# Layer-1 attention with unsplit fp32 softmax weights on TensorE's column quarters, and expert rows scattered straight to the output

**Trace summary.** The page is one execution under the profiler, slowest core; times in us unless marked ns, Lnnn a source line. Parts: engine busy times, 40 slices in busy tenths (PEclk is TensorE's granted clock), DMA queues, the critical chain, the costliest instruction groups (busy, mean ns, idle before and its releaser), DMA issues. The chain is left out here.

```text
span 2031.4 us, 48649 instructions
## 1 busy us (share of the span) xinstructions
PE 1473.7 (73%) x15966; PEld 1038.8 (51%) x15967; DVE 1319.3 (65%) x3033; ACT 971.2 (48%) x2015; POOL 647.1 (32%) x624
## 2 busy tenths in 40 slices
PE   6995888788887878564526518888988886888810
PEld 3552444344443443453405417878978886566610
DVE  6874887878987885676316646877787882344411
ACT  4662665655655655221326605655565673343400
POOL 5551000000000000342750015656566784000056
PEclk9996998989998988555657857888798997999965
DMA  4777322322322320000324554445454512111123
GB/s 116 194 177 223 65 60 45 70 44 60 70 45 60 63 52 8 7 0 10 109 98 170 205 85 79 80 75 92 68 92 80 91 29 87 43 47 46 42 76 97
DMA packets 122335, 160.51 MB, mean 79 GB/s; under 512 B 29008, under 2 KB 99408, under 8 KB 116944
## 3 DMA queue, kind: packets, MB, share of 16 engines
q1 hardware_dynamic: 118096, 150.09, 31.9%
q0 software_dynamic: 4096, 8.40, 1.4%
HBM read 86.84 MB, written 66.06 MB: 75 GB/s over the span
## 5 line engine op out<-in xcount | busy, mean ns | idle before, releaser
L699 ACT ACTIVATE BIG<-psST 128x512 f32<-128x512 f32 (+1 forms) x768 | 362.1, 523 | 278.1 <-PE psST L666 276.9
L722 DVE TENSOR_REDUCE NM<-psS 128x1 f32<-128x512 f32 (+3 forms) x1024 | 428.8, 471 | 99.4 <-PE psS L642 93.0
L1298 POOL TENSOR_TENSOR HX<-HX 128x512 f16<-128x512 f32 x256 | 302.4, 1186 | 197.3 <-ACT HX L1409 196.9
L1404 ACT ACTIVATE HX<-psST 128x512 f32<-128x512 f32 x256 | 152.9, 597 | 235.6 <-PE psST L1337 234.0
L633 PE MATMUL psS<-BIG 48*128 48x512 bf16 (+3 forms) x1024 | 157.6, 321 | 121.2 <-DVE NM L722 90.5
L1453 DVE TENSOR_REDUCE NM<-psS 128x4 f32<-128x512 f32 x256 | 174.4, 683 | 108.2 <-PE psS L1320 107.5
L610 POOL TENSOR_TENSOR BIG<-BIG 128x128 f32<-128x128 f32 x64 | 26.1, 408 | 576.2 <-DVE BIG L740 576.2
L1352 PE MATMUL psO<-HX,VG 128*128 128x128 f16 x2048 | 175.0, 234 | 37.7 <-DVE HX L1462 36.7
L679 PE MATMUL psO<-BIG 128*32 128x512 f32 (+3 forms) x2048 | 189.5, 466 | 0.0
L633 PEld LDWEIGHTS psS<-BIG 48*128 48x128 bf16 x1024 | 50.6, 95 | 246.4 <-DVE NM L722 202.7
L660 PE MATMUL psST<-BIG 50*128 50x512 bf16 (+3 forms) x1024 | 151.3, 317 | 17.5 <-DMA BIG<-NP 11.0
(11 more groups left out here) (177 smaller groups left out, 2933.4 us busy)
## 6 DMA issues: line engine op xcount, KB each, us to landing
BIG<-k_parts SPq DMA_DIRECT2D x256, 64.0 KB
BIG<-q_stack SPq DMA_DIRECT2D x64, 192.0 KB
r_parts<-r SPq DMA_DIRECT2D x24, 512.0 KB
BIG<-q_parts SPq DMA_DIRECT2D x192, 64.0 KB
BIG<-r_parts SPq DMA_DIRECT2D x32, 384.0 KB
q_stack<-OT_all SPq DMA_DIRECT2D x32, 192.0 KB, 2.8
k_parts<-OT_all SPq DMA_DIRECT2D x32, 192.0 KB, 2.9
BIG<-k_parts SPq DMA_DIRECT2D x64, 96.0 KB
```

Of the source, the lines that this page charges most:

```text
L699: nc.scalar.activation(PR[:, v % PRING, ab, 0:w], psST[:, (2 * v + ab) % 3, 0:w], ACT.Exp)\
L722: ins = nc.vector.tensor_reduce(NM[:, g % 2, n:n + 1], psS[:, (2 * u + ab) % 3, c0:c0 + (qb + 1) * P], AX.X, ALU.max, negate=True)
L1298: nc.gpsimd.tensor_tensor(P21[:, v % RING, :], PR1[:, v % RING, :], P11[:, v % RING, :], ALU.subtract).then_inc(p21_done, 1)
L1404: nc.scalar.activation(PR1[:, v % RING, :], psST1[:, v % 2, :], ACT.Exp).then_inc(exp1_done, 1)
```

**Starting point.**

| what | value |
|---|---|
| time, median of 3 (lowest to highest) | 2041.5 us (2031.2 to 2058.44) |
| profiled execution: its own time, its span | 2033.09 us, 2031.4 us |
| mean granted TensorE clock | 0.836 of full speed |
| busy of the span: PE, PEld, DVE, ACT, POOL | 1473.7, 1038.8, 1319.3, 971.2, 647.1 us |
| 1300 to 1350 us (layer-1 attention): PE, DVE, ACT, POOL busy | 41.24, 38.02, 28.43, 30.96 us, clock 0.90 |
| 1450 to 1500 us (the same): PE, DVE, ACT, POOL busy | 45.45, 39.69, 31.17, 32.73 us, clock 0.87 |
| all transfers | 160.51 MB in 122335 packets, mean 79 GB/s |

**Computes.**

```python
def _L1_attn_ref(query, in_proj_weight, in_proj_bias, rel_k_table, rel_v_table, out_w, out_b):
    T, B, E = query.shape                # 16, 512, 128
    ...
    scores = jnp.einsum('nqd,nkd->nqk', q, k) + jnp.einsum('nqd,qkd->nqk', q, rel_k)
    probs = jax.nn.softmax(scores, axis=-1)
    attn = jnp.einsum('nqk,nkd->nqd', probs, v) + jnp.einsum('nqk,qkd->nqd', probs, rel_v)
    ...
def _L1_ffn_ref(hidden_states, router_w, gate_w, up_w, down_w):
    routing_indices = jnp.argmax(router_logits, axis=-1)
    for e in range(E):
        mask = (routing_indices == e)[..., None]
        xe = jnp.where(mask, hidden_states, 0.0)
        ...
        ye = jnp.einsum('sbi,hi->sbh', jax.nn.silu(g) * u, down_w[e])
        out = out + jnp.where(mask, ye, 0.0)
...
x = x + _L1_attn_ref(xn, ...) + _L1_ffn_ref(xn, ...)
```

**Modification.** The exponentials stay fp32 and whole, and so does V: the value matmul is one fp32 matmul per block and head, 32 columns of the array wide, four side by side (PR1 becomes a ring of 8; the split work on ScalarE, GpSimd and VectorE goes). The copy to OS1 moves from VectorE to ScalarE, 64 copies instead of 128. The relative-value matmul is done in two halves on 64 x 64 quadrants. The row maximum is kept in two bf16 parts instead of three. Each stack is loaded in two halves, 26 transfers a group instead of 13, in runs of 1 KB. The loop of layer-0 attention is written out. The gate and up weights are loaded during the attention; the sum after attention goes to DRAM (x2_rows) too. Rows in sorted_x carry their token number; in the expert stage GpSimd gathers the block's x2 rows and scatters the finished rows to the output, so that sorted_y and the final gather and addition go.

```diff
-        sorted_x = nc.dram_tensor("sorted_x", [NBLK * P, D], F32, kind="Internal").ap()
-        sorted_y = nc.dram_tensor("sorted_y", [NBLK * P, D], F32, kind="Internal").ap()
+        sorted_x = nc.dram_tensor("sorted_x", [NBLK * P, D + 1], F32, kind="Internal").ap()
+        x2_rows = nc.dram_tensor("x2_rows", [B * S, D], F32, kind="Internal").ap()
...
-            for u in range(NU):
-                body(0, u, lambda lag, u=u: u - lag >= 0)
-            with eng.Fori(1, B // 2) as i:
-                for u in range(NU):
-                    body(i, u, lambda lag: True)
-            for u in range(LAG_NORM + 1):
-                body(B // 2, u, lambda lag, u=u: u - lag < 0 and lag > 0)
+            for i in range(B // 2 + 1):
+                for u in range(NU if i < B // 2 else LAG_NORM + 1):
+                    body(i, u, lambda lag, w=i * NU + u: 0 <= w - lag < B // 2 * NU)
...
-                batch(0, 0, True, False)
-                sp.wait_ge(zero_out, 16 * NZ)
-                with sp.Fori(0, B // 2 - 1) as i:
-                    batch(i * 2 + 1, 1, False, False)
-                    batch(i * 2 + 2, 0, False, False)
-                batch(B - 1, 1, False, True)
+                sp.wait_ge(cleared, ZERO_CLEAR)
+                for n in range(B):
+                    batch(n, n % 2, n == 0, n == B - 1)
+                    if n == 0:
+                        sp.wait_ge(zero_out, 16 * NZ)
...
+        GUW = sb(ctx, "GUW", [P, NE, 2 * FI])
+        gw_in, x2_out = sem("gw_in"), sem("x2_out")
...
+        PRING1 = 8
+        PR1 = hx[:, 0:PRING1 * S].rearrange("p (r x) -> p r x", r=PRING1)
+        OS1 = hx[:, PRING1 * S:(PRING1 + 4) * S].rearrange("p (g t k s) -> p g t k s", g=2, t=B, s=BS)
+        VG1 = sb(pd, "VG1", [P, 2, NBT, 2, GW])
...
+                def load(st, pair, g, m):
+
+                    def half(stack, r0, r1):
+                        rows = stack[r0:r1, g].rearrange("p h (f m n) s -> p (h f) m (n s)", f=2, m=2)
+                        return rows[:, :, m]
+
+                    def source(parts):
+                        rows = parts[bass.ds(st, 1), :, pair * GW1:(pair + 1) * GW1, :]\
+                            .rearrange("a t (d h) s -> (a t) d (h s)", d=HD)
+                        return rows.rearrange("t d (x m c) -> t d x m c", x=4, m=2)[:, :, :, m]
+                    q, k = source(q1_parts), source(k1_parts)
                     for r, t in enumerate((0, 0, 0, 1, 1, 2)):
-                        sp.dma_start(QS1[r * HD:(r + 1) * HD, g].rearrange("p h k s -> p (h k s)"),
-                                     rows[t]).then_inc(stack1_in[g], 16)
-                    rows = k1_parts[bass.ds(st, 1), :, pair * GW1:(pair + 1) * GW1, :]\
-                        .rearrange("a t (d h) s -> (a t) d (h s)", d=HD)
+                        sp.dma_start(half(QS1, r * HD, (r + 1) * HD), q[t]).then_inc(stack1_in[g][m], 16)
                     for r, t in enumerate((0, 1, 2, 0, 1, 0)):
-                        sp.dma_start(KS1[r * HD:(r + 1) * HD, g].rearrange("p h k s -> p (h k s)"),
-                                     rows[t]).then_inc(stack1_in[g], 16)
+                        sp.dma_start(half(KS1, r * HD, (r + 1) * HD), k[t]).then_inc(stack1_in[g][m], 16)
                     rows = r1_parts[bass.ds(st, 1)].rearrange("a t f (k g h) s -> g (a t f k) (h s)", g=NPAIR, h=2)
-                    sp.dma_start(QS1[NROW:NROW + 3 * B, g].rearrange("p h k s -> p (h k s)"),
-                                 rows[pair]).then_inc(stack1_in[g], 16)
+                    sp.dma_start(half(QS1, NROW, NROW + 3 * B), rows[pair].rearrange("p (x m c) -> p x m c", x=4, m=2)[:, :, m])\
+                      .then_inc(stack1_in[g][m], 16)
...
+                for n in range(4):
+                    c0 = n % 2 * (HD + 1)
+                    sp.dma_start(RV1[GW * n:GW * n + HD + 1, :, c0:c0 + HD + 1],
+                                 a["ident"][0:HD + 1, 0:HD + 1].unsqueeze(1).to_broadcast([HD + 1, B, HD + 1])).then_inc(rv_in, 16)
+                    for t in range(B):
+                        sp.dma_start(RV1[GW * n + B:GW * n + 2 * B, t, c0:c0 + HD],
                                      a["relv"][MAXREL - t:MAXREL - t + B, :]).then_inc(rv_in, 16)
+                sp.dma_start(GUW[:, :, :], a["gate_up"].rearrange("p (e f) -> p e f", e=NE)).then_inc(gw_in, 16)
+                def ahead(st, pair):
+
+                    g = pair % 4
+                    put_maxima(st * NPAIR + pair, g)
+                    for m in range(2):
+                        if not (isinstance(st, int) and st == pair == m == 0):
+                            wait_apart(sp, exp1_done, st * (2 * NU1) + (pair * GU1 - GU1 + 4 * m + 6))
+                        load(st + (pair + 3) // NPAIR, (pair + 3) % NPAIR, (g + 3) % 4, m)
+                for pair in range(NPAIR):
+                    ahead(0, pair)
+                with sp.Fori(1, NST - 1) as st:
                     for pair in range(NPAIR):
+                        ahead(st, pair)
                 for pair in range(NPAIR):
                     if pair + 3 < NPAIR:
+                        ahead(NST - 1, pair)
+                    else:
+                        put_maxima((NST - 1) * NPAIR + pair, pair % 4)
+                for b in range(B):
+                    sp.wait_ge(x2_done, b + 3)
+                    sp.dma_start(x2_rows[b * S:(b + 1) * S, :].rearrange("(n p) d -> p n d", p=P), X[:, b])\
+                      .then_inc(x2_out, 16)
...
-                with pool.Fori(0, NG1) as j:
-                    for v in range(GU1):
-                        pool.wait_ge(p11_done, j * GU1 + (v + 1))
-                        nc.gpsimd.tensor_tensor(P21[:, v % RING, :], PR1[:, v % RING, :], P11[:, v % RING, :],
-                                                ALU.subtract).then_inc(p21_done, 1)
+                pool.wait_ge(d_vg, 2)
+
+
+                with pool.Fori(0, NG1 // 2) as i:
+                    for g in range(2):
+                        wait_apart(pool, pv1_done, i * 4 + (2 * g + 2))
+                        nc.gpsimd.tensor_copy(VG1[:, g, :, :, 0:HD],
+                                              VT[:, bass.ds(i * 2 + g, 1)].rearrange("p a (k h e) -> p (a k) h e", k=NBT, e=HD))\
+                          .then_inc(vg1_done, 1)
...
-                        for n, k in enumerate(ks):
-                            for m, part in enumerate((P11, P21)):
-                                ins = nc.tensor.matmul(psO1[:, v // 2 % 2, n * P:(n + 1) * P], VG1[:, g, k, 64 * h:64 * h + P],
-                                                       part[:, v % RING, n * P:(n + 1) * P], start=(h == n == m == 0),
-                                                       stop=(h == m == 1 and n == 3))
+                        if v % GU1 == 3:
+                            pe.wait_ge(vg1_done, group1(i, v) + 1)
+                        pe.wait_ge(o1_evac, i * (NU1 // 4) + (v // 4 + 1))
+                        pe.wait_ge(exp1_done, i * NU1 + (v + 3))
+                        for n in range(4):
+                            for c, w in enumerate(range(v - 3, v + 1)):
+                                h, ks = blocks1(w)
+                                ins = nc.tensor.matmul(psO1[GW * c:GW * (c + 1), v // 4 % 2, n * P:(n + 1) * P],
+                                                       VG1[:, v // GU1 % 2, ks[n], h, :],
+                                                       PR1[:, w % PRING1, n * P:(n + 1) * P], start=True, stop=True)
...
-                            ins = nc.tensor.matmul(psF1[:, t, :], OS1[:, v // GU1 % 2, t].rearrange("p k s -> p (k s)"),
-                                                   RV1[:, t, :], start=True, stop=True)
+                            for f in range(2):
+                                r64 = rows(f, 64)
+                                ins = nc.tensor.matmul(psF1[r64, t, :], OS1[r64, v // GU1 % 2, t].rearrange("p k s -> p (k s)"),
+                                                       RV1[r64, t, :], start=True, stop=True)
...
-                        nc.scalar.activation(PR1[:, v % RING, :], psST1[:, v % 2, :], ACT.Exp).then_inc(exp1_done, 1)
-                    if has(L_S + 1):
-                        v = u - L_S - 1
-                        act.wait_ge(exp1_done, i * NU1 + (v + 3))
-                        act.wait_ge(pv1_done, i * NU1 + (v + 1))
-                        nc.scalar.copy(P11[:, v % RING, :], PR1[:, v % RING, :]).then_inc(p11_done, 1)
+                        if v % 4 == 0:
+                            act.wait_ge(pv1_done, i * (NU1 // 4) + (v // 4 + 3))
+                        nc.scalar.activation(PR1[:, v % PRING1, :], psST1[:, v % 2, :], ACT.Exp).then_inc(exp1_done, 1)
+                    if has(L_E) and (u - L_E) % 4 == 3:
+                        v = u - L_E
+                        m = v % GU1 // 4
+                        act.wait_ge(pv1_done, i * (NU1 // 4) + (v // 4 + 5))
+                        if m == 0:
```

(154 more changed lines are left out.)

164 lines of the change are left out of this document (58 added, 106 removed).

**Forecast.** The prediction took TensorE as the limit of layer-1 attention and summed 95 us there, 70 for the final gather, 10 for early weights and 12 for written-out loops to 187 us saved: 1855 us, range 1785 to 1925.

**After the run.** The kernel now needs 7.2% more time.

The kernel takes 2162.24 us (median of 10, 2155.83 to 2178.08) against 2045.21 us (2004.53 to 2070.66): the ratio is 1.072, 95% interval 1.064 to 1.080. The profiled execution took 2151.46 us, span 2149.7 us, mean granted clock 0.802.

The account below looks back on a forecast made before the run.

Parts of the forecast that it names:

- I keep 15 us back for that and for a longer start: Layer-1 attention: 15 us held back from the saving, for loads in 1 KB pieces and a longer start.
- strongest way to slower: Layer-1 attention: SyncE issues 28 transfers a pair, not 16; if issuing already set 14.4 us, 25 us; kernel 2295 us; slower 0.03.
- TensorE's gain: Layer-1 attention: cheaper matmuls bring a pair from 12.9 to about 9.6 us at full clock; 110 us saved as granted.
- the value matmuls: Layer-1 attention: 1024 fp32 matmuls replace 2048 split ones; 0.38 us a set, 3.0 us a pair instead of some 3.8.
- the relative values: Layer-1 attention: 64x64 halves side by side halve the 0.31 us per matmul, 2.5 us less a pair.
- the forecast of the undisturbed pair: Layer-1 attention: a pair falls to about 9.6 us at the full clock.
- That TensorE is the limit: Layer-1 attention, old kernel: TensorE bounds the stage, about 44 of 50 us busy, 12.9 us a pair at full clock.
- Writing out the loop of layer-0 attention: Written-out loops remove TensorE's six stalls at loop turns, 19.2 us, not all on the path: 12 us saved.
- The expert stage: Experts: the final gather of some 85 us goes, counted as 70 us; weights loaded early save 10 us.
- That GpSimd would slow the blocks: Experts: two indirect transfers a block take 2.5 us of GpSimd against 2.8 us a block, fitting barely; blocks may slow.

Follow-up runs that it names:

- run 278: Not a follow-up run: in "one 4 KB run 278 ns", run means one 4 KB piece per partition, and 278 ns is the issue time on SyncE.

**Why the prediction was wrong.**

The kernel is 7.2% slower because SyncE cannot issue the half loads fast enough. A half load of q or k costs 669 ns of issue against 278 ns for a whole one, there are 24 of them for each of 32 head pairs, and SyncE is occupied almost without a gap (one of 3.0 us and no other over 0.6 in 590 us). The row maxima, which it issues in between, reach TensorE late, and a pair takes 20.5 us instead of 14.6. Shown from both sides: with the whole loads put back the changed kernel took 1927.5 us, 0.945 of before, and with the half loads alone added to the old kernel it took 2294.3 us (one run) against 2051.3.

- **The step that failed** is the allowance "I keep 15 us back for that and for a longer start" for loads in smaller pieces: the sum had no term for the time in which SyncE issues them. The loss there was 236 us: 182 in the pace, and 54 before the first maxima, where SyncE issues 78 loads instead of 39 and 36 more transfers for the relative values (19 us of the 54 stay with the whole loads put back). The prediction did name this as its strongest way to slower, 28 issues a pair, 25 us a pair and 2295 us, and gave it 3%. That the direction and the rough size of this way came out is in part luck. The prediction made it hang on issuing already setting the old pair, and that was not so: in 13.6 us of the old kernel SyncE waited for others for 6.7 us. It counted issues at one price, and it was the price of one issue that rose. The profile had a number to doubt the 15 us with: a transfer of one row of maxima, 32 short runs, took 590 ns to issue in the old kernel, and 28 x 0.59 = 16.5 us is more than the 14.4 us a pair took; only the whole loads were at 278 ns.
- **Why half a load costs more to issue than a whole one.** With the same 26 transfers cut so that each partition's half is one run of 4 KB, an issue took 278 ns and the kernel 1914.1 us, 0.933 of before. So neither the halving nor the count did it, but the four runs of 1 KB in 8 partitions. Halves of 48 partitions in the same four runs took 325 ns, and whole loads of 48 partitions 320 ns. What sets the difference between 8 and 48 partitions was not tried.
- **TensorE's gain** was put at 110 us: 12.9 to 9.6 us a pair at the full clock, about 11 us as granted. Its two parts were off in opposite directions. Busy time fell by 2.3 us a pair for the value matmuls (175.0 to 101.8 us in all), where 0.8 was forecast: 32 records, four sets of four, took 1.08 us at the full clock, 0.27 us a set instead of 0.38. For the relative values it fell by 1.4 us (156.4 to 111.0 us), where 2.5 was forecast (all at the clocks of the two traces, 0.836 and 0.802 in the mean). Their sum was near, so the forecast of the undisturbed pair was partly luck: with no reload of the stacks most pairs took 10.1 us, against 13.2 us with the old matmuls and no reload. What the sum lacked is what disturbs a pair. In the new kernel without reloads TensorE stalls for some 4 us where its loop turns, every fourth pair, and the clock falls behind it (0.51 from 1426 to 1450 us, around one such stall). So the mean pair is 11.6 us against 13.5, and the matmuls are worth 1.9 us a pair, 60 us. With real loads (the whole ones) only 0.9 us a pair is left, 13.75 against 14.63: TensorE then also waits for the stacks to land, 37 us in 350.
- **That TensorE is the limit** of layer-1 attention was right for the old kernel up to about 1.1 us a pair: leaving out the reloads took the old kernel to 0.980 (0.969 to 0.990) of its time.
- **Writing out the loop of layer-0 attention** was put at 12 us, by the six stalls of 3.2 us. Alone it saved 2.3% (1.6 to 3.0%), some 47 us, of which the trace shows 43 in this stage. The granted clock, 0.87 to 0.93 in the 50 us windows with a loop turn, is 1.00 in eight of nine windows with the loop written out (0.97 in the ninth). The mis-sized term is the clock behind a stall: 0.50 for 6.8 to 10.2 us from about the end of each of the six on.
- **The expert stage** was put at 80 us (70 for the gather, 10 for the weights) and gave 66: some 85 us went at the end and 13 at the start, but a block takes 3.28 us instead of 2.85, 31 us more over the 72 blocks. That GpSimd would slow the blocks was foreseen; which wait holds a block was not tried.

Of issuing, the Trainium skill says (DMA: Bandwidth & Descriptors, "Issuing engines are not separate DMA queues") that the time to initiate a transfer is usually small relative to the transfer itself. The traces show the opposite here: SyncE issues through all of a pair's 20.5 us, beside a DMA share of 0.20.

Of the clock, the Trainium skill (TensorE: Matmul & The Clock Gate, "What's actually happening") says that "the default state is throttled, and activity releases the throttle". The traces agree: 0.87 to 0.93 in the windows with six stalls in layer 0, 1.00 in all but one of the windows without a stall, and 0.64 where TensorE is busy for 27.6 of 50 us.

**What to carry to other kernels.**

Before transfers are cut smaller, add up what the issuing engine spends in one period: number times the measured issue time of that form of transfer, not of another. An engine that issues loads and, in the same order, small transfers on the critical path makes the critical ones wait behind the loads. A stall of a few microseconds in front of TensorE can cost more than its length, because the matmuls behind it run at the lower clock: here six stalls of 3.2 us cost 43 us. A mean time per period hides such stalls, so read the periods one by one before a sum of matmuls is called wrong.

**What the runs showed of the hardware.**

- The issue time on SyncE does not follow the bytes: 8 partitions of one 8 KB run took 278 ns, of one 4 KB run 278 ns, of four 1 KB runs 669 ns; 48 partitions of one 8 KB run took 320 ns, of four 1 KB runs 325 ns.
- On the queues the small pieces were not the slower ones. At the same pace of 13.7 us a pair, packets of 8 KB took 699 ns on average (whole loads) and packets of 4 KB 227 ns (halves in one run); packets of 1 KB took 56 ns in the changed kernel, at a slower pace.
- A loop turn of some 3 us in layer 0 cost more than twice its length: 43 us of the stage for six of 3.2 us. From about the end of each on, the granted clock was 0.50 for 6.8 to 10.2 us.
- In layer-1 attention with the new matmuls and no reloads, TensorE stalled for 3.8 to 4.3 us at each of six loop turns; with the old matmuls and no reloads no such stall is in the trace.
